# Feature pairs in 32-column blocks, weights packed in that order, table towers between the products

**Profile.** The page is one execution under the profiler, slowest core; times in us unless marked ns, Lnnn a source line. Parts: engine busy times, 40 slices in busy tenths (PEclk is TensorE's granted clock), DMA queues, the critical chain, the costliest instruction groups (busy, mean ns, idle before and its releaser), DMA issues.

```text
span 1473.6 us, 16091 instructions
## 1 busy us (share of the span) xinstructions
PE 1429.7 (97%) x6246; PEld 1170.6 (79%) x6246; DVE 1221.6 (83%) x1068; ACT 395.3 (27%) x297; POOL 75.2 (5%) x67
## 2 busy tenths in 40 slices
PE   2789999999999999999999999999999999999999
PEld 1567888888888888888888888888888888888887
DVE  1867898888898888888888887988889888889894
ACT  1333223223222232222322222223222232222223
POOL 6860000000000000000000000000000000000000
PEclk9999999999999999999999999999999999999999
DMA  4424332422424333233332233322333323324320
GB/s 141 134 84 129 127 130 85 135 93 87 140 85 130 98 114 103 96 101 99 114 111 89 92 107 114 106 93 87 117 110 101 98 85 116 110 95 135 123 77 1
DMA packets 66337, 154.39 MB, mean 105 GB/s; under 512 B 11793, under 2 KB 11793, under 8 KB 66322
## 3 DMA queue, kind: packets, MB, share of 16 engines
q1 hardware_dynamic: 63070, 151.34, 32.5%
q0 software_dynamic: 1792, 1.84, 0.6%
q10 hardware_dynamic: 1460, 1.05, 0.3%
HBM read 153.14 MB, written 1.05 MB: 105 GB/s over the span
## 4 chain that ended last, share of the span: by engine, by line
PE 93%; POOL 5%; issue 2%; ACT 0%; DMA 0%; DVE 0%; POOLq 0%; DVEq 0%
PE psum L756 92%; POOL tower_in L359 5%; PE psum L738 0%; PE psum L747 0%; DMA tower_in<-in_L_rec_emb_tables,row 0%; POOLq L73 0%; ACT result L476 0%; PE psum L734 0%; PE psum L820 0%; POOL rank_i L341 0%; DVEq L508 0%; DVE tower_in_t L706 0%; ACT hidden L469 0%; ACT hidden L401 0%; POOL w L339 0%
## 5 line engine op out<-in xcount | busy, mean ns | idle before, releaser
L756 PE MATMUL psum<-x_head,w_head 128*128 128x512 f32 x2056 | 491.9, 389 | 2.9 <-ACT feat L407 2.1
L756 PE MATMUL psum<-x_head,w_tail 128*128 128x512 f32 x2056 | 491.7, 389 | 0.0
L756 PE MATMUL psum<-x_tail,w_head 128*128 128x512 f32 x2056 | 491.7, 389 | 0.0
L756 PEld LDWEIGHTS psum<-x_head,w_head 128*128 128x128 f32 x2056 | 385.7, 188 | 84.6 <-ACT feat L407 4.6
L756 PEld LDWEIGHTS psum<-x_head,w_tail 128*128 128x128 f32 x2056 | 385.9, 188 | 80.2
L756 PEld LDWEIGHTS psum<-x_tail,w_head 128*128 128x128 f32 x2056 | 385.9, 188 | 80.2
L431 ACT CAST w_head<-w_ij 128x1024 fp32r<-128x1024 f32 x129 | 135.0, 1047 | 990.5 <-PE psum L756 933.1
L606 DVE STREAM_SHUFFLE prod<-cur 128x1024 f32<-128x1024 f32 x254 | 332.0, 1359 | 0.0
L619 DVE TENSOR_TENSOR w_tail<-w_ij,w_head 128x1024 fp32r<-128x1024 f32 x129 | 157.7, 1222 | 192.5 <-ACT w_head L431 192.5
L624 DVE TENSOR_TENSOR x_tail<-prod,x_head 128x2048 fp32r<-128x2048 f32 x129 | 294.1, 2280 | 8.7 <-ACT x_head L433 8.7
L612 DVE TENSOR_TENSOR prod<-prod,cur 128x2048 f32<-128x2048 f32 x127 | 291.7, 2297 | 0.4
(11 more groups left out here) (49 smaller groups left out, 57.2 us busy)
## 6 DMA issues: line engine op xcount, KB each, us to landing
w_ij<-in_L_rec_pw SPq DMA_DIRECT2D x257, 256.0 KB
w_ji<-in_L_rec_pw SPq DMA_DIRECT2D x127, 512.0 KB
staged<-features_dram SPq DMA_DIRECT2D x16, 512.0 KB
staged<-features_dram SPq DMA_DIRECT2D x64, 128.0 KB
features_dram<-feat ACTq DMA_DIRECT2D x4, 256.0 KB, 3.1
tower_in<-in_L_rec_emb_tables,row POOLq DMA_INDIRECT x56, 3.4
w_ji<-in_L_rec_pw SPq DMA_DIRECT2D x1, 256.0 KB
w<-in_L_rec_sw SPq DMA_DIRECT2D x7, 8.0 KB, 2.4
```

The costliest lines, as they stand in the source:

```text
L756: return pe.matmul(psum[:, bank, :], w[:, parity, u, nt * P:(nt + 1) * P], x[:, parity, u, cols(h)], start=start, stop=stop)
```

**Starting point.**

| what | before |
|---|---|
| time, median of 3 runs | 1473.16 us (1472.9 to 1483.39) |
| span of the profiled execution | 1473.6 us |
| TensorE busy (matmul) | 1429.7 us, 97% |
| VectorE busy | 1221.6 us, 83% |
| ScalarE busy | 395.3 us, 27% |
| GpSimd busy | 75.2 us, 5% |
| share of the time of the 16 DMA engines, main queue | 32.5% |
| chain that ended last | TensorE 93%, GpSimd 5%, issue 2% |
| granted TensorE clock, 40 to 60 us / 140 to 1440 us | 0.83 / 1.00 |
| mean of one VectorE operation of a step: weight sum, weight tail, multiply, product tail | 1229, 1222, 2297, 2280 ns |

**Task.**

```python
dense_out = jnp.maximum(dense_features @ dw1 + db1, 0.0) @ dw2 + db2
matches = sparse_features[:, :, None] == tokenizers[None, None, :]
idx = jnp.argmax(matches, axis=2)
gathered = emb_tables[jnp.arange(emb_tables.shape[0])[None, :], idx]
h = jnp.maximum(jnp.einsum('bfe,feh->bfh', gathered, sw1) + sb1, 0.0)
sparse_out = jnp.einsum('bfh,fho->bfo', h, sw2) + sb2
concat = jnp.concatenate([dense_out, sparse_out.reshape(sparse_out.shape[0], -1)], axis=1)
outer = jnp.einsum('bi,bj->bij', concat, concat)
flattened = outer.reshape(concat.shape[0], -1)
logits = jnp.maximum(flattened @ pw1 + pb1, 0.0) @ pw2 + pb2
return jax.nn.sigmoid(logits).squeeze()
```

**Modification.** Features are split into eight blocks of 32 columns. A tile is a pair of blocks (a, b) and four rotations of b against a, one for each 32-lane quarter; pairs of the dense block with itself come first (steps 0 and 1), and steps that need table f follow when f is there. The host packs pw1 in the order of the tiles, both orders of a pair side by side, so a step's weights are one transfer of 1 MB. The rotated lower blocks come from DRAM, where features are stored twice in a row (64 rows a block), so no shuffle is left. The dense tower starts from a packed input with both halves of the rows side by side and seeds the first operands directly; the token check runs in the middle of step 0; gathers start before it is done. Each table tower runs alone in bank 7, with products in the other banks between its links; bank 7 is parked three times. The cut diff follows (the evictions, the pieces of the first three steps and the end are left out where the text does not speak of them).

```diff
+N_BLOCKS, S = 8, 32
+def plan_steps():
+    steps = [(0, 1, 0, (0, 4)), (0, 1, 0, (8, 12))]
+    for b in range(1, N_BLOCKS):
+        for r in range(0, S, 8):
+            partners = b + 1 if r < S // 2 else b
+            for turn in (r, r + 4):
+                for a in range(0, partners - 1, 2):
+                    steps.append((a, 2, b, (turn,)))
+            if partners % 2:
+                steps.append((partners - 1, 1, b, (r, r + 4)))
+    return steps
...
+    WINDOWS = {4: (1, 2), 6: (3, 4), 8: (5, 6)}
...
+            def load_weights(step):
+                slot = step % W_RING
+                if step >= W_RING:
+                    sp.wait_ge(w_tail_ready, w_before(step - W_RING + 1))
+                tiles = 2 if step < LAST else 1
+                sp.dma_start(w_in[:, slot, 0:tiles], pair_pack[step, :, 0:tiles]).then_inc(w_loaded[slot], 16)
+            def load_upper(b):
+                sp.wait_ge(feat_stored[b], 32)
+                sp.dma_start(upper[:, b, :], feat_rows(64 * b, [[0, 4], [1, 32]])).then_inc(upper_loaded[b], 16)
+            def load_turned(n):
+                b, r = V_LOADS[n]
+                slot = n % V_RING
+                if n >= V_RING:
+                    sp.wait_ge(prod_ready, x_before(V_STEPS[n - V_RING][-1] + 1))
+                sp.wait_ge(feat_stored[b], 16 if b == 0 else 32)
+                for k in range(2):
+                    sp.dma_start(turned[:, slot, k, :], feat_rows(64 * b + r + 4 * k, [[1, 4], [1, 32]])
+                                 ).then_inc(turned_loaded[slot][k], 16)
...
+            sp.dma_start(dense_in[:], dense_pack).then_inc(dense_loaded, 16)
+            for u in range(2):
+                sp.dma_start(w_in[:, 0, u], pair_pack[0, :, u]).then_inc(w_first[u], 16)
+            load_weights(1)
+            sp.dma_start(tower0[:], tower_pack0).then_inc(tower0_loaded, 16)
+            load_weights(2)
+            sp.wait_ge(upper0_ready, NH)
+            sp.dma_start(feat_rows(0, [[1, 64]]), upper[0:64, 0, :]).then_inc(feat_stored[0], 16)
+            load_turned(0)
+            load_weights(3)
+            sp.dma_start(towers[:], tower_pack).then_inc(towers_loaded, 16)
+            sp.dma_start(head[:], head_pack).then_inc(head_loaded, 16)
+            load_weights(4)
+            load_weights(5)
+            store_features(0)
+            load_turned(1)
+            load_upper(1)
...
-            spread_lower(kind, 2 * s, s % 2)
-                v.tensor_tensor(prod[:, parity], prod[:, parity],
-                                cur[:, 0:1, :].to_broadcast([P, 2, B]), ALU.mult).then_inc(prod_ready, 1)
+                v.tensor_tensor(prod[:, parity], second, first, ALU.mult).then_inc(prod_ready, 1)
...
+            def window_step(step, tables):
+                parity = step % 2
+                others = [(term, u, bank) for term in range(3) for u in range(2) for bank in range(7)]
+                cuts = [0, 6, 14, 20, 26, 32, 38, 42]
+                for n in range(7):
+                    for at in range(cuts[n], cuts[n + 1]):
+                        term, u, bank = others[at]
+                        if (u, bank) == (0, 0):
+                            wait_term(term, step)
+                        product(bank, term, parity, u)
+                    if n < 6:
+                        f = tables[n // 3]
+                        if n % 3 == 0:
+                            if n == 0:
+                                pe.wait_ge(bank_parked, sorted(WINDOWS).index(step) + 1)
+                            else:
+                                pe.wait_ge(feat_ready, f)
+                            tower_transposes(f)
+                        elif n % 3 == 1:
+                            tower_layer1(f)
+                        else:
+                            tower_layer2(f)
+                pe.wait_ge(feat_ready, tables[1] + 1)
+                for term in range(3):
+                    for u in range(2):
+                        ins = product(TOWER_BANK, term, parity, u, start=term == 0 and u == 0)
+                ins.then_inc(steps_done, 1)
+            pe.wait_ge(dense_loaded, 16)
+            pe.matmul(psum[:, TOWER_BANK, :], dense_in[:, HALF:HALF + P], dense_in[:, 0:HALF], start=True, stop=True
+                      ).then_inc(dense_layer1, 1)
...
+    pair_pack[:, :, :, 0] = pw1[(i * C + j).transpose(0, 2, 1)]
+    pair_pack[:, :, :, 1] = pw1[(j * C + i).transpose(0, 2, 1)]
+    pair_pack[:, :, :, 1][(i == j).transpose(0, 2, 1)] = 0.0
```

More of the change, by code:

```diff
@@ L33, with step_tiles, rec_kernel @@
 P = 128
-def rec_kernel(nc, dense, sparse, tokens, emb, dw1, db1, dw2, db2, sw1, sb1, sw2, sb2, pw1, pb1, pw2, pb2, out):
-    B, D_DENSE = dense.shape
+N_BLOCKS, S = 8, 32
+C = N_BLOCKS * S
+def plan_steps():
[9 more added lines that the diff above has]
+    return steps
+STEPS = plan_steps()
+LAST = len(STEPS)
+def step_tiles(step):
+    a, n_a, b, rounds = STEPS[step]
+    return [(a + i, b, turn) for turn in rounds for i in range(n_a)]
+def rec_kernel(nc, dense_pack, seed_pack, query_pack, tokens, emb, tower_pack0, tower_pack, head_pack, pair_pack, out):
+    B = out.shape[0]
     F, CARD, E = emb.shape
[L39 to L42, removed]
+    N_HID = pair_pack.shape[-1]
     HALF = 512
[L44 to L66, removed]
+    BT, NH, NT = B // P, B // HALF, N_HID // P
+    HT = HALF // P
+    W_RING, V_RING = 4, 3
+    WINDOWS = {4: (1, 2), 6: (3, 4), 8: (5, 6)}
+    UNROLLED = 10
     CHUNK = 1000
@@ L70, in rec_kernel, with x_before, w_before @@
     Q = BT * F
-    assert CARD % CHUNK == 0 and CARD % TOK_P == 0 and STEPS == 129
+    assert CARD % CHUNK == 0 and CARD % TOK_P == 0 and LAST == 128 and NT * NH == 8
+    X_PIECES = {0: 4, 1: 2, 2: 2}
+    W_PIECES = {0: 2}
+    def x_before(step):
+        return sum(X_PIECES.get(s, 1) for s in range(step))
+    def w_before(step):
+        return sum(W_PIECES.get(s, 1) for s in range(step))
+    V_LOADS = [(0, 8)] + [(b, r) for b in range(1, N_BLOCKS) for r in range(0, S, 8)]
+    V_STEPS = {n: [s for s, (a, n_a, b, rounds) in enumerate(STEPS) if s and (b, rounds[0] // 8 * 8) == key]
+               for n, key in enumerate(V_LOADS)}
+    V_OF_STEP = {s: n for n, steps in V_STEPS.items() for s in steps}
+    V_LAST = len(V_LOADS)
     with ExitStack() as ctx:
@@ L194, in rec_kernel @@
         result_stored = sem("result_stored")
[L196 to L259, removed]
+        END_ORDER = [6, 7, 0, 1, 2, 3, 4, 5]
@@ L305, in _ @@
-            for m, n, first, before in ((64, 8, FIRST_64, N_BLOCKS), (128, 16, FIRST_128, N_BLOCKS + 4)):
-                with sp.Fori(0, 4) as k:
-                    for s in range(n):
-                        sp.wait_ge(w_tail_ready, k * n + (first + s + 1 - W_RING))
-                        w_step_loads(sp, (GROUP, m), 0, k * (2 * n) + 2 * s, s % W_RING)
-                        if s == 0:
-                            stage_round(sp, (GROUP, m), k, k + before)
-            step = FIRST_TAIL
@@ new lines, in _ @@
+            load_weights(5)
+            store_features(0)
+            load_turned(1)
+            load_upper(1)
+            load_turned(2)
+            load_weights(6)
+            n = 3
+            for step in range(7, LAST + 1):
+                load_weights(step)
+                done = step - W_RING
+                if done in WINDOWS:
+                    for f in WINDOWS[done]:
+                        store_features(f)
+                    for f in WINDOWS[done]:
+                        load_upper(f + 1)
+                while n < V_LAST and V_STEPS[n - V_RING][-1] <= done:
+                    load_turned(n)
+                    n += 1
@@ new lines, in _ @@
+            assert n == V_LAST
+            slot = V_LAST % V_RING
+            sp.wait_ge(prod_ready, x_before(V_STEPS[V_LAST - V_RING][-1] + 1))
+            for k in range(2):
+                sp.dma_start(turned[:, slot, k, :], feat_rows(16 * k, [[64, N_BLOCKS], [1, 16]])
+                             ).then_inc(turned_loaded[slot][k], 16)
+            for h in range(NH):
+                sp.wait_ge(result_ready, h + 1)
+                sp.dma_start(out.rearrange("(a n) -> a n", a=1)[:, cols(h)], result[:, cols(h)]
+                             ).then_inc(result_stored, 16)
@@ L347, in _, with gather @@
+            emb_rows = emb.rearrange("f c e -> (f c) e")
+            def gather(f, landed):
+                for t in range(BT):
+                    pool.indirect_dma_start(
+                        out=tower_in[:, f, t % HT, t // HT, :], out_offset=None, in_=emb_rows,
+                        in_offset=bass.IndirectOffsetOnAxis(ap=row[:, t, f:f + 1], axis=0),
+                    ).then_inc(landed, 16)
+            pool.wait_ge(rows_ready, 1)
+            gather(0, gathered[0])
             pool.wait_ge(bad_ready, 1)
-            bad = pool.value_load(bad_count[0:1, 0:1], min_val=0, max_val=TOK_P)
+            bad = pool.value_load(bad_count[0:1, 0:1], min_val=0, max_val=1)
@@ L364, in _ @@
```

(299 more changed lines are left out.)

655 lines of the change are left out of this document (253 added, 402 removed).

**After the run.** Change in run time: +0.39%.

The changed kernel takes 1484.36 us (median of 20 runs, 1482.29 to 1485.87), the kernel before 1477.69 us (median of 20, 1471.39 to 1484.47): a ratio of 1.0039, 95% interval 1.0024 to 1.0053. Nothing was won; it is 0.4% slower. The kernel before scatters by 0.9% from run to run, and its profiled execution, with a span of 1473.6 us, is one of its shorter ones.

What follows compares the result with a forecast made beforehand. TensorE was taken to bound the kernel, with 6168 products at 0.2267 us. First product 10 + products 1398.3 + towers 13 + bubbles 10 + end 5 = 1436 us; predicted 1437 us, range 1427 to 1454 us.

Steps and rivals of the forecast that it cites:

- 10 us of bubbles and lower clock: Steps 0 to 2: small VectorE pieces, a turned block's store and load, and tower 0 through DRAM cost 10 us.
- a turned block priced as a store and a place behind 3 MB of weights: Thin first steps: the turned block takes a store (3 us) and a load behind 3 MB of weights.
- The rival that was named: Packed weights and turned blocks in one queue: 1 MB loads 0.35 us late in 128 steps, 45 us, about 1481 us; slower 0.02.
- The products' rate: TensorE, once under way: a product every 0.2267 us without a break, 6168 products, 1398.3 us.
- 330 us less of VectorE work: VectorE, 83% busy, stays below the 10.9 us of 48 products; faster work there buys nothing.
- the rest of the sum: Time beside the 1398.3 us of products: 10 before the first, 13 for towers, 10 of bubbles, 5 at the end.
- Up to the first product: Start: TensorE begins near 4 us, seven links of 0.5 to 1 us follow, first product near 10 us.
- seven towers: Towers, with products between their links: about 1.9 us each, 13 us in all.
- the end: End of the kernel: keeps 5 us, with some 5.4 us after the last product before the change.
- the 0.64 that was put down: In each tower's cost of about 4 x 0.14 + 0.64 + 0.64, or 1.9 us, the 0.64 us terms.
- A seed of the dense features: Start: one of seven links before the first product, each put at 0.5 to 1 us.

**Why the prediction was wrong.**

- **The main cause.** The prediction was 1437 us, some 36 us faster; measured were 1484.36 us, 0.4% slower. The change gained 40.8 us ahead of the first product (12.9 us against 53.7), but between the first product and the last it spends 67.3 us on what is not products (33.5 and 33.8), where the kernel before spent 16.1 us. About half of the 67.3 us is due to the loads of feature blocks: the turned (rotated) and the upper blocks are loaded with an access pattern whose outermost dimension is 4, and such a transfer ran at 98 to 113 GB/s with 2 tenths of the DMA engines busy. With the same rows loaded in four transfers of 32 rows the kernel took 1449.74 us, 0.979 of the kernel before, and 32.9 us are left of the 67.3.
- **The mechanism.** Transfers with 2, 4 and 8 as their outermost size moved 49, about 100 and about 195 GB/s, at 1, 2 and 5 tenths of 16 engines: each outermost entry brought one engine. The trace's records show 2, 4 and about 8 packets of the queue in flight in those stretches; which engine carried a packet is not on record. Two runs with other operands, whose rows are all different, separate the pattern from the addresses: 4 groups of 32 rows took 1480.24 us, and 128 rows in one dimension 1446.46 us. The Trainium skill, in "DMA: Bandwidth & Descriptors", section "Why a DMA increments its semaphore by 16 and not by 1", says that a transfer is given the largest number of engines, up to 16, that divides the slowest dimension (of more than one entry) of both its patterns. The traces agree, by the three rates just named.
- **How this became waits.** The loads of new features come in bursts: an upper block and four turned halves after the first table, two upper blocks beside turned halves after each later pair of tables, 512 KB each, all through the same narrow path. From 100 to 215 us the 1 MB weight loads that share the queue landed 22.9 us after their issue, two steps' worth, and with four weight buffers used in turn that came too late: TensorE stood still for 12.12 us at step 12 (a step is 48 products). With 32-row transfers they landed in 5.5 us. Part of the delay comes before the issue, since SyncE issues all these loads one after the other. In the first 215 us of the kernel after a single issue took as much as 9.97 us, and at most 1.49 us with 32-row transfers; and SyncE stood 27.8 us, in three waits between 90 and 215 us, until stored features had landed that the next upper blocks read, with the following weight loads behind it. With 32-row transfers it has no such wait there.
- **The step that failed.** The prediction held that the loads would keep up: it put 10 us of bubbles and lower clock on the thin first steps, with a turned block priced as a store and a place behind 3 MB of weights, and nothing on the steps after them beside the towers. It asked how many bytes a load stands behind, not how many engines carry it. Measured, the stretch from the first product to the second half of step 2 loses 33.5 us, and only 15.8 us without the narrow loads (39.37 us for 104 products), some 2 us of it in the first tower. From there to the last product 33.8 us were lost, and 17.1 us without them (13.1 of it in the six towers, 2.7 in logits).
- **The rival that was named was the right family in the wrong place.** It had weight loads come 0.35 us late in all 128 steps, and was put aside because the DMA engines of before were a third busy. A mean share could not exclude it: after stands at 36.5% and waits, in its flat stretches, while a quarter of the engines' time is used. In later steps one pair of turned halves comes every two to eight steps, and the four weight buffers do cover it: TensorE waits for no load after 210 us.
- **The clock after a wait.** Each of the long waits is paid a second time. TensorE idled for 12.1 us up to 209.73 us; the granted clock was 0.50 (1.2 GHz) from 205 to 210 us and 0.59 from 210 to 214 us, and the 16 products after the wait took 215.17 - 209.73 = 5.44 us, not 3.63. In the run with 32-row transfers the clock was 1.00 throughout these stretches. The view is that of stretches (us, TensorE busy, weight loads, VectorE, ScalarE, GpSimd, clock, DMA share, GB/s) of after:

```profile
197.00:205.00 8.00, 0.61 (x3) 0.19 (x1) 0.00 (x0) 0.00 (x0) 0.00 (x0) 0.66 0.46 124
205.00:210.00 5.00, 0.27 (x1) 0.27 (x2) 2.68 (x3) 1.04 (x1) 0.00 (x0) 0.50 0.66 205
210.00:214.00 4.00, 4.00 (x11) 3.14 (x12) 4.00 (x2) 0.00 (x0) 0.00 (x0) 0.59 1.02 249
```

- **What was right.** The products' rate did not change (0.2270 and 0.2267 us), and 330 us less of VectorE work bought nothing. Without the narrow loads the kernel's 1449.74 us lie inside the range of 1427 to 1454 us, but the rest of the sum was somewhat short too: 49.8 us beside the products, where 38 were predicted. Up to the first product it took 12.9 us, not 10; seven towers about 15 us, not 13 (2.18 us each for the six between products); thin steps 13.6, not 10; the end 6.8 us, not 5 (4.1 after the last product, 2.7 in logits between the last products). Some 1.3 us more lie spread over the steps with towers. Of the 13.6 us, 4.0 are two seeds (the matmuls that make the first operands) behind the first product, 3.0 are waits, and some 5.8 are lost by products that came at half rate. One reason is a reading error: each matmul of a tower layer is recorded as two rows, so the 5.14 us over x8 in the profile before are four matmuls, and a layer of a tower costs 0.86 to 0.90 us in the kernel after, not the 0.64 that was put down. A seed of the dense features, taken for less than 1 us, took 1.4 to 2 us (four in 5.50 us, then two of 2.07 us), at the half rate of TensorE's first 25 us.

**What to carry to other kernels.**



**What was not expected of the hardware.**

With all engines busy, the 32-row loads of repeated feature rows ran mostly at 227 to 287 GB/s where 128 neighbouring rows ran at 333 to 442 GB/s, both at 8 to 9 tenths. Whether the repeated rows or the smaller transfers do this was not separated. It cost no time that shows: the two runs differ by 3 us (1449.74 and 1446.46 us), and that stands before the second half of step 2 (52.24 us against 48.90), where the last transfer for the first upper block is issued behind eleven others (5.0 us) in the one run and behind two (0.9 us) in the other. From there on both take the same 1395.8 to 1395.9 us.

The first products of after ran at half their rate, although the views print a granted clock of 1.00 from 12 to 20 us. That 1.00 stands for no measurement: the record of the clock in this trace begins at 25.56 us. TensorE's timeline before it:

```profile
20.02 2.93 PE L633 MATMUL psum<-x_head,w_tail 128*128 128x512 f32 x6
22.74 2.76 PE L633 MATMUL psum<-x_tail,w_head 128*128 128x512 f32 x6
```

The first six products take 2.72 us to the start of the next six, 0.453 us each, twice 0.2267. In the runs with 32-row transfers and with 128 neighbouring rows the record begins earlier, at 24.11 and 23.14 us, and the eighteen products that start at 20.0 us take 6.2 and 5.7 us there, against 6.9 us in after. So they come at full rate from where the record begins, at 1.00. That TensorE ran at 1.2 GHz until then fits the rate, as an estimate from these rows; no row records it.
